# Second nucleus step of a four-layer graph network: a threshold search split 6/5 instead of 5/6 between ScalarE and VectorE

**Trace summary.** The page is one execution under the profiler, slowest core; times in us unless marked ns, Lnnn a source line. Parts: engine busy times, 40 slices in busy tenths (PEclk is TensorE's granted clock), DMA queues, the critical chain, the costliest instruction groups (busy, mean ns, idle before and its releaser), DMA issues. The chain is left out here.

```text
span 2808.7 us, 34014 instructions
## 1 busy us (share of the span) xinstructions
PE 2445.9 (87%) x12711; PEld 1584.4 (56%) x12752; DVE 1682.2 (60%) x2354; ACT 1278.6 (46%) x1686; POOL 375.1 (13%) x297
## 2 busy tenths in 40 slices
PE   5969969999777998789998798886999998999799
PEld 2457859999735876545555444443444444444377
DVE  0790069999476144376651599999999901333145
ACT  5151089999334041122221466888998112333132
POOL 0000013333205400022220042220000000000000
PEclk7989979999898999889999899997999999999899
DMA  6104022222016213100002210002000004332212
GB/s 268 47 3 186 1 107 81 81 81 81 27 49 201 102 43 99 63 12 19 19 17 66 98 61 34 34 32 105 20 20 16 19 19 159 96 93 77 75 39 90
DMA packets 84063, 192.47 MB, mean 69 GB/s; under 512 B 11968, under 2 KB 16064, under 8 KB 79552
## 3 DMA queue, kind: packets, MB, share of 16 engines
q1 hardware_dynamic: 81616, 186.38, 18.9%
q10 hardware_dynamic: 2304, 4.20, 0.4%
HBM read 135.50 MB, written 55.05 MB: 68 GB/s over the span
## 5 line engine op out<-in xcount | busy, mean ns | idle before, releaser
L648 PE MATMUL hd_ps<-hd_V,hd_B 128*128 128x198 bf16 x4096 | 360.7, 249 | 32.9 <-DVE hd_B L604 32.9
L648 PEld LDWEIGHTS hd_ps<-hd_V,hd_B 128*128 128x128 fp8e4 x4096 | 357.0, 98 | 36.7 <-DVE hd_B L604 20.4
L662 ACT ACTIVATE hd_B<-hd_s1b,steep_s 128x2048 fp8e4<-128x2048 f32 x176 | 334.8, 1988 | 31.8 <-PE hd_ps L648 28.6
L1644 PE MATMUL n_banks<-X,AT 128*128 128x512 bf16 x1504 | 334.1, 379 | 1.2
L1661 PE MATMUL n_banks<-X,n_WT 128*128 128x512 f32 x512 | 249.0, 638 | 30.0 <-ACT n_WT L1758 30.0
L1644 PEld LDWEIGHTS n_banks<-X,AT 128*128 128x128 fp8e4 x1536 | 150.5, 98 | 181.9 <-issue 1.1
L153 PE MATMUL cs_psY<-cs_w,cs_xT 128*128 128x512 f32 x512 | 233.2, 599 | 16.3 <-ACT cs_xT L2129 11.3
L1373 PE MATMUL n_banks<-X,n_WT 128*128 128x512 f32 x512 | 231.1, 599 | 7.1 <-ACT n_WT L1412 7.1
L621 DVE TENSOR_SCALAR hd_B<-hd_s1b,minus_s 128x2048 fp8e4<-128x2048 f32 x80 | 146.5, 1895 | 140.8 <-DMA hd_s1b<-s_rows 140.8
L536 PE MATMUL lo_ps<-lo_V,AT 128*128 128x264 bf16 x1536 | 182.0, 281 | 24.0 <-ACT C L528 12.5
L1661 PEld LDWEIGHTS n_banks<-X,n_WT 128*128 128x128 f32 x512 | 101.0, 205 | 145.9 <-issue 122.5
(11 more groups left out here) (266 smaller groups left out, 3528.5 us busy)
## 6 DMA issues: line engine op xcount, KB each, us to landing
raw<-in_adjT SPq DMA_DIRECT2D x16, 1024.0 KB, 7.8
hd_s1b<-s_rows SPq DMA_DIRECT2D x16, 1024.0 KB, 6.5
ns_raw<-in_adj SPq DMA_DIRECT2D x64, 256.0 KB, 3.1
values<-lo_V SPq DMA_DIRECT2D x16, 792.0 KB, 12.2
hd_V<-values SPq DMA_DIRECT2D x16, 792.0 KB, 4.3
l_rows<-x SPq DMA_DIRECT2D x32, 256.0 KB, 2.6
Xf<-n_obuf SPq DMA_DIRECT2D x32, 256.0 KB, 2.0
cs_in<-Xf SPq DMA_DIRECT2D x32, 256.0 KB, 2.7
```

The lines of the kernel that those rows point to most:

```text
L648: last = nc.tensor.matmul(ps[q][:, i // 2, (i % 2) * PARTS * BOTH:(i % 2 + 1) * PARTS * BOTH], B[h % 2][:, j, (q * QT + i) * P:(q * QT + i ...
L662: last = nc.scalar.activation(B[h % 2][:, j, :], s1b[h % 2][:], ACT.Sigmoid, bias=gat.steep_s2[:, j, h:h + 1], scale=STEEP, saturate=False)
L1644: last = nc.tensor.matmul(out, k.AT[:, j, node * P:(node + 1) * P], k.X3[:, j, n, :], start=False, stop=j == NT - 1 and n == PARTS - 1)
```

**Starting point.**

- time, median of 3 runs: 2813.14 us (2807.36 to 2813.19)
- the profiled execution: time, span: 2810.48 us, 2808.7 us
- busy in the span: PE, PEld: 2445.9 us (87%), 1584.4 us (56%)
- busy in the span: DVE, ACT, POOL: 1682.2 us (60%), 1278.6 us (46%), 375.1 us (13%)
- mean granted TensorE clock: 0.941

**Task.**

```python
def _adj_from_feats(Xa, W1, W2, W3):            # P_TOP = 0.9, TAU = 1.0
    Q = Xa @ W1
    K = Xa @ W3
    logits = Q @ W2 @ K.T / TAU                  # 2048 x 2048
    n = logits.shape[1]
    order = jnp.argsort(-logits, axis=1)
    vals = jnp.take_along_axis(logits, order, axis=1)
    probs = jax.nn.softmax(vals, axis=1)
    csum = jnp.cumsum(probs, axis=1)
    k_i = jnp.sum(csum < P_TOP, axis=1) + 1      # how many of a row are kept
    keep = jnp.arange(n)[None, :] < k_i[:, None]
    masked_sorted = jnp.where(keep, vals, -jnp.inf)
    rows = jnp.arange(n)[:, None]
    masked = jnp.full_like(logits, -jnp.inf).at[rows, order].set(masked_sorted)
    return jax.nn.softmax(masked, axis=1)
...
for s in range(STEPS):                           # STEPS = 2
    A = _adj_from_feats(Xa, W1, W2, W3)
    Xf = R @ Xf                                  # R = (S + I) / row sums
    Xa = A @ Xa
    Z = Z + (Xf @ U1s[s] + Xa @ U2s[s])
Y = X + Z
mu = Y.mean(axis=-1, keepdims=True)
var = Y.var(axis=-1, keepdims=True)
return (Y - mu) * jax.lax.rsqrt(var + LN_EPS) * gamma + beta
```

**Modification.**

`ROUNDS` (ScalarE's halvings for each pair but the first) goes from 5 to 6 and `BITS` (VectorE's) from 6 to 5; the sum stays 11. `RANGE`, half the logarithmic width with which the search starts, goes from 7.56 to 7.5 octaves. ScalarE's order of operations is the same code: the new round enters at the end of the loop `for r in range(3, ROUNDS)`, so that the third hop of an iteration is copied within that loop and no longer behind it. For pair 0 VectorE still does eleven halvings, six of them on the logarithmic scale.

```diff
@@ -1505,9 +1505,9 @@
     PAIR = 2
     NP = NT // PAIR
     OBUFS = 3
-    ROUNDS, BITS = 5, 6
+    ROUNDS, BITS = 6, 5
     NEARLY = 1.0 - 2.0 ** -17
-    RANGE = 7.56 * float(np.log(2.0))
+    RANGE = 7.5 * float(np.log(2.0))
     MIDDLE = RANGE - 1e-5
     HOPS_FIRST = 10
     HOPS_AFTER = (3, 3, 1, 3, 3, 3, 3, 3)
```

**Predicted.** The prediction took VectorE and ScalarE as balanced before, ScalarE's iteration setting the period after. Six longer periods (+57 us) less 5 us behind the last search make +52 us: 2865 us, range 2846 to 2882 us.

**After the run.** New time over old: 1.0185, so slower.

The changed kernel takes 2864.51 us (median of 4 runs, 2859.57 to 2866.01) against 2813.16 us: a ratio of 1.0185, 95% interval 1.0172 to 1.0199. It is 51 us slower.

A forecast was written before the change was run, and what follows sets the result against it.

The forecast's parts named there:

- VectorE looks like the bound, but the two are balanced: Second nucleus step: VectorE is busy almost throughout, yet over six 79.05 us periods ScalarE waited 5.4 us for buffers, VectorE 5.3 us.
- ScalarE's iteration takes 78.2 us of its own: Six periods between pairs 1 and 7: (474.3 - 5.4)/6 us, ScalarE's buffer waits for VectorE removed, waits for TensorE included.
- One more round costs 12.2 us a pair, nearly without a gap: ScalarE's search: the added round for both tiles of a pair takes 2082.33 - 2070.14 = 12.2 us.
- The period becomes 90.4 us if ScalarE's waits for TensorE stay, 4 us less if those for the turned weights vanish; I take 88.5 us: Time between pair starts: ScalarE's 78.2 + 12.2 us, less up to 23.9/6; 88.5 us taken, 9.4 more than before.
- Behind the last search VectorE's shorter selection gives back 5 us: After ScalarE's last search, VectorE's selection has one halving less, saving 5 us once.
- Pair 0 pays nothing, and the search of pair 1 has slack: Start of the step: pair 0 keeps eleven halvings and pair 1's search has slack, so no time is added.
- The way to the other side: ScalarE's slack hides the round, VectorE stays the bound, seven later pairs save 5.3 us each: 2776 us; faster given 0.03.

**Why the prediction was right.**

The main cause: ScalarE's part of the search became the limit of every period, a period being the time from VectorE's start on one pair of tiles to its start on the next, in which ScalarE searches ahead for a later pair. The sixth round added 69.5 us of busy ScalarE time to the six periods between pair 1 and pair 7, and only 10.8 us of that, net, fitted into its idle time, so the pairs start 88.8 us apart and not 79.05 us; that is +58.7 us, of which 5.1 us come back behind the last search. With ScalarE's round added and VectorE left at six halvings the kernel took 2875.8 us, with VectorE's halving taken away and nothing added 2793.9 us, beside 2813.2 us before and 2864.5 us with both. With the two passes of ScalarE's sixth round cut from 2048 to 256 columns, and all else as in the changed kernel, it took 2830.3 us, and the pairs started 83.4 us apart.

- "VectorE looks like the bound, but the two are balanced": right as an average over the six periods, and this was the step that decided the sign. The busy shares hid it: VectorE was busy 450.2 of 474.3 us and ScalarE 409.4. In the row of slices VectorE reads 9 in 24 to 32 and ScalarE 6 to 9 in 24 to 31, not in all of 23 to 33. Period by period the limit changed hands: in the first three, 81.4 us long, VectorE never waited for the search and ScalarE waited up to 2.5 us for a buffer; at the end of the sixth VectorE waited 5.3 us. But with VectorE's halving taken away alone, those six periods gave back 4.1 us of the 32 us that were taken out, and VectorE waited for ScalarE in all of them.
- "ScalarE's iteration takes 78.2 us of its own": close. It is the six periods less 5.4 us of waits for a buffer from VectorE, but 3.1 us of waits for a row's largest logit are VectorE's too, which leaves 77.6 us. With VectorE's halving taken away, ScalarE limits every period and it is 78.4 us long. All these figures hold waits for TensorE.
- "One more round costs 12.2 us a pair, nearly without a gap": right. ScalarE's busy time grew by 69.5 us and the short gaps between its operations by 3.6 us, 73.1 us in six periods, where 6 x 12.2 is 73.2.
- "The period becomes 90.4 us if ScalarE's waits for TensorE stay, 4 us less if those for the turned weights vanish; I take 88.5 us": it was 88.8 us, but the reason given for taking something off was wrong. ScalarE's waits for the turned weights stayed (25.6 us before, 24.5 us after). In the order of the kernel they stand between a copy, a product and the next turn, through which ScalarE and TensorE go by turns; that this keeps them is my reading, which no run tested. What vanished within the six periods were the waits for VectorE to free a buffer (5.4 to 0 us), which the forecast had counted, and those for a row's largest logit (3.1 to 0 us) and for a hop (4.6 to 0 us), which it had not. The point between the two bounds was a choice with no row behind it, and that it came within 0.3 us of the period was luck; the bounds themselves were sound.
- "Behind the last search VectorE's shorter selection gives back 5 us": 5.1 us, from 138.2 to 133.2 us. With the sixth halving back on VectorE it was 137.2 us. With the change TensorE no longer waits there for VectorE's weights (3.2 us before, 0 after, 2.8 us with the halving back), which is 3.2 of the 5.1 us. How the rest divides is not shown. TensorE's work counts in this part: with a third of the hops' matmuls left out it fell to 120.7 us.
- "Pair 0 pays nothing, and the search of pair 1 has slack": right, that part took 129.8 us before and 130.3 us after.
- The way to the other side, all seven later pairs saving 5.3 us (2776 us), needed ScalarE to hide 73 us. Its idle time fell by 10.8 us.

A second sign would have been misleading: in the six periods TensorE waits 96.2 us for ScalarE's copies of the weights after the change, where it was 24.7 us, and the mean granted clock is 0.88 of full speed in place of 0.93. These do not set the pace: with a third of the hops' matmuls left out the six periods stayed at 533.1 us, at a mean clock of 0.83. The waits come with ScalarE's longer list: with the sixth round's passes over 256 columns they were 67.8 us.

**What to carry to other kernels.**

When two engines hand work to each other once a period, the period is the longer of the two lists, waits on third engines included; a share of 95% beside one of 86% can be a balance. Before moving work, find the waits in both directions: 5.3 us one way and 8.5 us the other (5.4 for buffers, 3.1 for largest logits) in six periods meant that neither engine was far ahead of the other, and ScalarE's 64.9 us of idle time in all were less than the 73 us to be placed. Not all idle time is room: 14.3 us of ScalarE's waits went away, those for the turned weights hardly moved, and the new operations brought 3.6 us of short gaps of their own. Moving one halving also changed its price, 5.3 us for a pair on VectorE and 12.2 us on ScalarE, which needs two passes and a chain of short operations for each tile.

**What the runs showed of the hardware.**

- A pass of ScalarE from one SBUF tile to another takes 2.093 us over 2048 columns and 0.599 us over 256: 0.83 ns a column (1.494 us / 1792) and about 0.39 us that don't depend on the length. Before the run with 256 columns I had put its short pass at 0.34 us from the rows of a 512-column copy out of PSUM (0.59 us), and that made the estimate of the saving 17% too large (7.0 us for 6.0). The Trainium skill, in "VectorE: DVE Perf Modes", section "The TRN2 errata — SBUF-src ops pay a fixed extra latency per instruction", gives such an operation of ScalarE as 224 cycles plus one for each column at 1.2 GHz, from which I estimate 1.89 and 0.40 us for these two passes; the slope agrees with the runs, the part that is independent of the length is 0.2 us larger in them.
- The period was 81.4 us in the first three periods before and 75.5 us in the fourth, and VectorE was busy 78.1 and 72.6 us of it. In the first three GpSimd splits hops as well. Six passes of one kind took 2656 ns each in the first period and 2350 ns in the fourth; the first line is of 1706.4:1787.8 and the second of 1950.5:2026:

```profile
L1922 DVE SCALAR_TENSOR_TENSOR n_tie<-n_E,n_pairs 128x2048 bf16<-128x2048 f32 x6 | 15.9, 2656 | 0.2
...
L1922 DVE SCALAR_TENSOR_TENSOR n_tie<-n_E,n_pairs 128x2048 bf16<-128x2048 f32 x6 | 14.1, 2350 | 0.2
```

  Larger in sum is what two kinds of two-column operations lost: the comparison at L1925 took 484 in place of 160 ns and the halving of the step at L1931 410 in place of 170 ns, together 3.4 of the 5.5 us of busy time. The timeline has such coincidences side by side (start us, us): a GpSimd subtraction that took 1.16 us at 1719.56 us, where no long pass of VectorE ran beside it, took 3.08 us beside the pass below, and that pass took 2.69 us in place of 2.35 us.

```profile
1726.13 3.08 POOL L1885 TENSOR_TENSOR n_part_rest<-n_obuf,n_parts 128x512 f32<-128x512 f32 x1
...
1725.50 2.69 DVE L1922 SCALAR_TENSOR_TENSOR n_rank<-n_E,n_pairs 128x2048 f16<-128x2048 f32 x1
```

  That the two slow each other is read from these coincidences; no run took GpSimd's work away.
